# Attention kernel: sampled row maxima of two query blocks in one matmul, sampled keys copied by VectorE, maxima in three parts over three PSUM buffers

## The chip, the cores and the metric

The kernel runs on one core of one Trainium2 chip. The metric is the device time of one execution in microseconds; the median of three runs of the kernel before is 3913.04 us.

## The reference

One transformer layer on x of shape (4, 2048, 256): `x + attention(ln(x)) + ffn(ln(x))`. The attention has 16 heads of 16 values. Its score adds a plain dot product and a "helical" part: the head's queries and keys are projected to 32 pairs, each pair is normalised to length one, and pairs are multiplied and summed.

```python
q_hel = einsum('bshd,hed->bshe', qh, Whel) + bhel      # 64 values per token and head
qn, kn = l2norm of each pair of q_hel, k_hel           # then a fixed reordering of the pairs
helical = einsum('bhpsc,bhptc->bhst', qn, kn) / 32
dot = einsum('bshd,bthd->bhst', qh, kh) / 4
attn = softmax(0.5 * dot + 0.5 * helical, axis=-1)
out = einsum('bhst,bthd->bshd', attn, vh)              # then @ Wo.T + bo
```

The FFN part has a shared expert and eight routed ones with the two best kept for each token.

## The kernel before

Three phases follow each other. `tokens` (the first 641 us) does the layer norm, the projections, the router and the FFN, and writes queries, keys and values of each head to memory (QS, KS, VS), each query and key as a high and a low part. `attention` runs over 64 heads (4 batches times 16). `project` multiplies by Wo and adds the FFN part.

In `attention` a head n goes through TensorE (PE) in two halves g = 0 and g = 1. In a half there are 16 scores (`score`, k = 0 to 15): each makes 128 keys by 1024 queries with four matmuls of 512 columns, into one of three PSUM buffers in turn (buffer 0, 1, 2, of two banks each). ScalarE (ACT) takes the exponential of each (line 806). Then `weigh` multiplies the half's probabilities with the values (64 matmuls of 512 columns with 32 columns of weights). All of it is one in-order queue per engine.

The next head is prepared between these. `helical(n + 1, e)`, e = 0 to 7, are eight single matmuls that project queries (e = 0 to 3) and keys (e = 4 to 7), all through one PSUM bank, `ps_h`. VectorE (DVE) copies each result out (`take`, line 965) before the next matmul may write it: `helical` number e waits for `hel_out` of the one before. Helicals 4 to 7 of head n + 1 stand behind the scores k = 1, 3, 5, 7 of g = 0, helicals 0 to 3 of head n + 2 behind those of g = 1. DVE's work for a head is a list in fixed order, which is quoted here because the change adds to it:

```python
take(n + 1, 4)
square_rough(n + 1, Q)
take(n + 1, 5)
ratio(n + 1, Q)
take(n + 1, 6)
newton(n + 1, Q)
take(n + 1, 7)
unit(n + 1, Q)
```

A bound for the softmax is taken from sampled maxima (`maxima`, line 899): each of 16 blocks of 128 queries is multiplied with 128 sampled keys (the first 8 of each 128), in 16 matmuls of 128 columns over 48 rows, between the scores and `weigh` of g = 0. They read the key and query rows that SyncE (SP) loads with `load_rows` (lines 714 to 722), and write score buffers 1 and 2. DVE reduces each buffer (line 1018); the result is turned by a small matmul (`turn_maxima`, line 907) behind the scores of g = 1 and goes back into the rows as a shift.

SP's queue for a head is: `load_rows(n + 1)` (four transfers), `load_src(n + 2, Q)`, `load_v`, `load_src(n + 2, K)`, `load_hel_w`, the placing of the normalised rows, `load_shift`, `store_o(n - 1)`. `every_key=True` is a second version that runs only if a flag says that the sampled bound failed; it is not executed here.

Of the kernel before, what the change touches and what calls it, by code (L numbers as in the profile page):

```python
# [29 lines left out]
WCOLS = W1_COL + NX * FH  # L30
GROWS = 6 * D + 2
B2_ROWS = 3 * (NE + 2)
# [588 lines left out]
def attention(nc, a, every_key):  # L621

    run = "again_" if every_key else ""
    with ExitStack() as ctx:
# [34 lines left out]

        const_ready, hel_w_in = sem("att_const_ready"), sem("hel_w_in")  # L660
        src_in, rows_in = [sem("q_src_in"), sem("k_src_in")], [sem("rows_in0"), sem("rows_in1")]
        v_in, o_stored = [sem("v_in0"), sem("v_in1")], [sem("o_stored0"), sem("o_stored1")]
# [30 lines left out]
        with nc.Block() as block:  # L693

            @block.sync
            def _(sp):
                def load_src(n, w):

                    rows = (a["QS"], a["KS"])[w][bass.ds(n, 1)]
                    for parity in range(2):  # L700
                        r, at = 3 * D * parity, parity * HALF
                        sp.dma_start(src[w][r:r + 2 * D, :].bitcast(F32),
                                     rows.rearrange("o a d t -> (o a d) t")[:, at:at + HALF]).then_inc(src_in[w], 16)
                        sp.dma_start(src[w][r + 2 * D:r + 3 * D, :].bitcast(F32),
                                     rows[:, 0].rearrange("o d t -> (o d) t")[:, at:at + HALF]).then_inc(src_in[w], 16)

# [40 lines left out]
                load_hel_w(0)  # L747
                load_src(0, Q)
                load_src(0, K)
# [4 lines left out]
                load_src(1, Q)  # L754
                load_src(1, K)
                load_v(1, 1)
# [4 lines left out]
                def pair(i, first, last):  # L761
                    for s in range(2):
                        n = i * 2 + s
                        more = not (last and s == 1)
                        if more:
                            wait(sp, scores_ready, n * PER_HEAD)
                            load_rows(n + 1, 1 - s)
                        if not last:
                            sp.wait_ge(hel_ready, (n + 1) * NHEL + NHEL // 2)
                            load_src(n + 2, Q)  # L770
                        if not last:
                            sp.wait_ge(v_ones_ready, n + 1)
                            load_v(n + 2, s)
                            sp.wait_ge(hel_ready, (n + 2) * NHEL)
                            load_src(n + 2, K)
# [16 lines left out]
            @block.gpsimd  # L792
            def _(pool):
                pool.memset(size[:, :], 0.0)
                pool.memset(ones_col[:, :], 1.0)
                pool.memset(log_shift[:, :], LOG_SHIFT).then_inc(const_ready, 1)

# [47 lines left out]
            def _(pe):  # L845
# [23 lines left out]

                def helical(h, e):  # L870
                    w, chunk, mine = HELICAL[e]
                    if chunk == mine == 0:
                        pe.wait_ge(src_in[w], (h + 1) * SRC_IN)
                        if w == Q:
                            pe.wait_ge(hel_w_in, (h + 1) * 16)
                            if every_key:
                                wait(pe, max_taken, h * MAX_PARTS)
                        else:
                            wait(pe, shift_done, h)
                    wait(pe, hel_out, h * NHEL + e)  # L880
                    pe.matmul(ps_h, hel_w[:, mine, :], src[w][:, chunk * 512:(chunk + 1) * 512], start=True, stop=True).then_inc(hel_ready, 1)  # L881

                def maxima(h, s, uses, part):

                    if part == 0:
                        pe.wait_ge(rows_in[s], uses * ROWS_IN)
                        if every_key:
                            pe.wait_ge(hel_out, (h + 1) * NHEL)
                    q, k = rows_b[Q][s][HX:HX + 3 * D, :], rows_b[K][s][HX:HX + 3 * D, :]
                    if every_key:  # L890
                        blk, grp = part // KEY_GROUPS, part % KEY_GROUPS
# [17 lines left out]
                for e in range(NHEL):  # L909
                    helical(0, e)  # L910
                for part in range(MAX_PARTS):
# [3 lines left out]
                for e in range(NHEL // 2):  # L915
                    helical(1, e)
                pe.wait_ge(max_taken, MAX_PARTS)

                def pair(i, first, last):
                    for s in range(2):  # L920
                        n = i * 2 + s
                        more = not (last and s == 1)
                        for g in range(NG):
# [3 lines left out]
                            for k in range(HALVES):  # L927
# [3 lines left out]
                                if more and g == 0 and k % 2 and k < NHEL:  # L931
                                    helical(n + 1, NHEL // 2 + k // 2)
                                if not last and g == 1 and k % 2 and k < NHEL:
                                    helical(n + 2, k // 2)
# [17 lines left out]
            def _(dve):  # L952
                for w in BOTH:
                    dve.memset(src[w][6 * D:GROWS, :].bitcast(F32), 1.0)
                for s in range(2):
# [52 lines left out]

                def take_maxima(h, part):
                    if every_key:  # L1010
                        for p in range(MAX_PARTS if part == 0 else 0):
                            dve.wait_ge(max_ready, h * MAX_PARTS + p + 1)
                            at = p // KEY_GROUPS
                            dve.tensor_reduce(row_max[:, p % KEY_GROUPS, at:at + 1], ps_h, AX.X, ALU.max).then_inc(max_taken, 1)
                    else:
                        half = TB // 2
                        dve.wait_ge(max_ready, h * MAX_PARTS + part + 1)
                        dve.tensor_reduce(row_max[:, 0, part * half:(part + 1) * half],  # L1018
                                          ps_s[:, SPARE[part], :].rearrange("p (r t) -> p r t", r=half), AX.X, ALU.max).then_inc(max_taken, 1)

# [70 lines left out]
                def pair(i, first, last):  # L1091
                    for s in range(2):
# [5 lines left out]
                        if more:  # L1098
                            copy_v(n + 1, 1 - s, i + 1 + s)
                            take(n + 1, 4)  # L1100
                            square_rough(n + 1, Q)
                            take(n + 1, 5)
                            ratio(n + 1, Q)
                            take(n + 1, 6)
# [185 lines left out]
```

## Time and profile before

| | |
|---|---|
| median of 3 runs | 3913.04 us (3907.19 to 3913.25) |
| the profiled execution | 3905.92 us, span 3904.1 us, mean granted clock 0.986 |
| TensorE matmul busy | 3759.5 us, 96% of the span |
| VectorE busy | 2823.8 us, 72% |
| ScalarE busy | 2575.6 us, 66% |
| SP's DMA queue | 455.79 MB, 50.0% of 16 DMA engines |

Starts and durations are in microseconds, and an engine's busy time is the union of its instructions. Matmuls are pipelined: each is shown with its latency, and consecutive ones overlap, so what one of them costs is the distance between two starts. The views' row `out<-in` names the written and the read tiles. "SPq" is SP issuing a DMA; its duration is that of the issue, and the landing is told apart.

### The profile page before, as it was taken

The page shows a single profiled execution, that of the slowest core. Times are in us where ns is not written, and L with a number is a line of the kernel's source. Part 1 is how long each engine was busy: PE and PEld are TensorE (multiplying, and loading weights), DVE is VectorE, ACT ScalarE, POOL GpSimd, SP SyncE. Part 2 cuts the span into 40 slices and gives each one's busy share as a digit, 9 for nine tenths or more (in the row PEclk, how much of TensorE's full clock was granted, in tenths as well). Part 3 has the DMA queues.
Part 4 walks back from the last instruction along what each step waited for, and adds up shares of the span by engine and source line. Part 5 has one row for each costly group of instructions (what it writes and reads, how often), then busy time and mean ns, then how long its engine had stood idle before and what let it go on. Part 6 is the DMA issues. An engine that isn't in the chain of part 4 may idle for free. (4 is left out here: it accounts for less than half of the span.)

```text
span 3904.1 us, 62883 instructions
## 1 busy us (share of the span) xinstructions
PE 3759.5 (96%) x21986; PEld 2699.3 (69%) x21986; DVE 2823.8 (72%) x3688; ACT 2575.6 (66%) x2790; POOL 110.2 (3%) x61
## 2 busy tenths in 40 slices
PE   7999996799999999999999999999999999999986
PEld 6888885566666666666666666666666666666655
DVE  7776765777777777777777777777777777777732
ACT  4454442577777777777777777777777777777750
POOL 1211110000000000000000000000000000000000
PEclk9999997899999999999999999999999999999998
DMA  6645443545444544445555555454454555555418
GB/s 213 197 144 162 145 152 89 119 108 107 107 107 107 107 107 107 107 108 109 110 110 110 110 109 108 107 107 107 107 107 107 110 110 110 109 108 109 106 42 261
DMA packets 289742, 465.28 MB, mean 119 GB/s; under 512 B 66516, under 2 KB 155378, under 8 KB 279290
## 3 DMA queue, kind: packets, MB, share of 16 engines
q1 hardware_dynamic: 281210, 455.79, 50.0%
q10 hardware_dynamic: 8448, 8.39, 0.6%
q8 instruction: 50, 0.82, 0.1%
q14 instruction: 34, 0.28, 0.0%
HBM read 179.49 MB, written 82.18 MB: 67 GB/s over the span
## 5 line engine op out<-in xcount | busy, mean ns | idle before, releaser
L806 ACT ACTIVATE sb_probs<-ps_attention 128x1024 f32<-128x1024 f32 x2048 | 1970.6, 1028 | 800.4 <-PE ps_attention L854 730.6
L854 PE MATMUL ps_attention<-sb_qa,sb_ka 128*128 128x512 f32 x4096 | 1302.7, 399 | 5.9 <-DMA sb_qb<-sb_shift_lo 5.9
L854 PE MATMUL ps_attention<-sb_qb,sb_kb 114*128 114x512 f32 x4096 | 1289.4, 396 | 0.0
L854 PEld LDWEIGHTS ps_attention<-sb_qa,sb_ka 128*128 128x128 f32 x4096 | 767.0, 190 | 281.9 <-issue 112.8
L866 PE MATMUL ps_attention<-sb_probs,sb_v_ones 128*32 128x512 f32 x8192 | 916.2, 593 | 0.0
L854 PEld LDWEIGHTS ps_attention<-sb_qb,sb_kb 114*128 114x128 f32 x4096 | 776.2, 189 | 180.9
L866 PEld LDWEIGHTS ps_attention<-sb_probs,sb_v_ones 128*32 128x32 f32 x8192 | 355.0, 110 | 450.6 <-issue 271.8
L965 DVE COPY sb_q_own<-ps_attention 128x512 f32<-128x512 f32 x128 | 88.0, 688 | 249.7 <-PE ps_attention L881 249.7
L1071 DVE RECIPROCAL sb_o_sum<-sb_o_sum 128x512 f32<-128x512 f32 x64 | 214.6, 3353 | 2.2
L284 ACT ACTIVATE sb_hid<-ps_tokens,sb_b_sb 128x512 f32<-128x512 f32 x144 | 99.3, 690 | 112.5 <-PE ps_tokens L348 109.8
L348 PE MATMUL ps_tokens<-sb_xt_hi,sb_w_hi 128*128 128x512 f32 x416 | 166.7, 401 | 5.5 <-DVE sb_xt_lo L463 2.4
L1018 DVE TENSOR_REDUCE sb_row_max<-ps_attention 128x8 f32<-128x1024 f32 x128 | 150.8, 1220 | 22.3 <-PE ps_attention L899 22.3
L348 PE MATMUL ps_tokens<-sb_xt_lo,sb_w_hi 128*128 128x512 f32 x416 | 164.9, 396 | 0.0
L348 PE MATMUL ps_tokens<-sb_xt_hi,sb_w_lo 128*128 128x512 f32 x416 | 164.8, 396 | 0.0
L373 PE MATMUL ps_tokens<-sb_w_hi,sb_hid_hi 128*128 128x256 f32 x576 | 163.6, 284 | 0.0
L377 PE MATMUL ps_tokens<-sb_w_hi,sb_hid_lo 128*128 128x256 f32 x576 | 162.8, 283 | 0.8 <-DVE sb_hid_lo L501 0.8
L374 PE MATMUL ps_tokens<-sb_w_lo,sb_hid_hi 128*128 128x256 f32 x576 | 162.5, 282 | 0.0
L1030 DVE TENSOR_SCALAR sb_shift_hi<-ps_attention 16x128 fp32r<-16x128 f32 x64 | 17.8, 279 | 185.1 <-PE ps_attention L907 185.1
L965 DVE COPY sb_q_mate<-ps_attention 128x512 f32<-128x512 f32 x128 | 88.5, 692 | 85.7 <-PE ps_attention L881 85.7
L1058 DVE COPY sb_o_sb<-ps_attention 128x512 f32<-128x512 f32 x64 | 44.3, 692 | 141.4 <-PE ps_attention L866 141.4
L881 PE MATMUL ps_attention<-sb_q_src,sb_hel_w 98*128 98x512 f32 x256 | 104.6, 408 | 40.9 <-DMA sb_q_src<-QS 15.9
L899 PEld LDWEIGHTS ps_attention<-sb_kb,sb_qb 48*128 48x128 f32 x1024 | 120.5, 190 | 23.5 <-issue 23.5
(132 smaller groups left out, 4288.5 us busy)
## 6 DMA issues: line engine op xcount, KB each, us to landing
sb_ka<-sb_k_high SPq DMA_DIRECT2D x256, 256.0 KB, 4.3
sb_gate_b<-GS SPq DMA_DIRECT2D x32, 1024.0 KB, 6.3
sb_qa<-sb_q_high SPq DMA_DIRECT2D x128, 256.0 KB, 3.6
sb_qa<-sb_q_low SPq DMA_DIRECT2D x128, 256.0 KB, 4.7
sb_qb<-sb_q_high SPq DMA_DIRECT2D x128, 256.0 KB, 5.3
sb_kb<-sb_k_low SPq DMA_DIRECT2D x128, 256.0 KB, 5.3
sb_q_src<-QS SPq DMA_DIRECT2D x128, 128.0 KB, 5.5
sb_k_src<-KS SPq DMA_DIRECT2D x128, 128.0 KB, 2.5
```

The costliest lines, as they stand in the source:

```text
L348: mm = pe.matmul(out, lhs[l](c), rhs[r](c), start=(k == 0), stop=(k == len(terms) - 1))
L373: pe.matmul(out, hid_hi[:, e, s * P:(s + 1) * P], w2_hi[:, e, :], start=False, stop=False)
L374: pe.matmul(out, hid_hi[:, e, s * P:(s + 1) * P], w2_lo[:, e, :], start=False, stop=False)
L377: mm = pe.matmul(out, hid_lo[:, e, s * P:(s + 1) * P], w2_hi[:, e, :], start=False, stop=(e == NX - 1))
L806: act.activation(probs[:, tb % GROUP, half * HALF:(half + 1) * HALF], ps_s[:, BUF[k], :], ACT.Exp, scale=0.125).then_inc(exp_done, 1)
L854: mm = pe.matmul(ps_s[:, BUF[k], c * 512:(c + 1) * 512], rows[K][s][0:depth, tb * P:(tb + 1) * P], rows[Q][s][0:depth, at:at + 512], start ...
L866: mm = pe.matmul(ps_o[32 * c:32 * c + 32, :], v_ones[:, s, V_SLOT[tb], :], probs[:, tb % GROUP, c * 512:(c + 1) * 512], start=(tb == 0), s ...
L881: pe.matmul(ps_h, hel_w[:, mine, :], src[w][:, chunk * 512:(chunk + 1) * 512], start=True, stop=True).then_inc(hel_ready, 1)
L899: mm = pe.matmul(ps_s[:, SPARE[part], r * P:(r + 1) * P], q[:, blk * P:(blk + 1) * P], sample, start=True, stop=True)
L965: dve.tensor_copy(dst[:, :].rearrange("p (q i) -> p q i", q=2)[:, :, chunk * 256:(chunk + 1) * 256], ps_h.rearrange("p (i q) -> p q i", q= ...
L1018: dve.tensor_reduce(row_max[:, 0, part * half:(part + 1) * half], ps_s[:, SPARE[part], :].rearrange("p (r t) -> p r t", r=half), AX.X, ALU ...
L1071: dve.reciprocal(o_sum[:, :], o_sum[:, :]).then_inc(o_step, 1)
```

## The change

The queries of helical projection, `q_src`, are now held for two heads, and serve the maxima too. `q_src` has in rows 0 to 47 the three parts of queries 0 to 1023 and in rows 64 to 111 those of queries 1024 to 2047. A new tile `k_sample` has the 128 sampled keys twice, block-diagonally: rows 0 to 47 with columns 0 to 127, and rows 64 to 111 with columns 128 to 255. So one matmul of 256 columns over 112 rows gives the products of two query blocks with the sampled keys, and 8 matmuls replace 16. DVE makes `k_sample` with two copies (`sample`), placed between `take(n + 1, 5)` and `ratio(n + 1, Q)`. The maxima go in three parts: 2 matmuls into `ps_h`, 4 into score buffer 1, 2 into half of score buffer 2; each part is reduced by one instruction.

```diff
-GROWS = 6 * D + 2
+PAR_ROW = 4 * D
+GROWS = PAR_ROW + 3 * D
...
-        src = [sb(f"{w}_src", [GROWS, HALF], F32R) for w in "qk"]
+        q_src = [sb(f"q_src{s}", [GROWS, HALF], F32R) for s in range(2)]
+        k_src = sb("k_src", [GROWS, HALF], F32R)
+        k_sample = None if every_key else sb("k_sample", [GROWS, 2 * P], F32R)
...
-        SPARE_NEXT = {min(k for k in range(HALVES) if BUF[k] == buf): part for part, buf in enumerate(SPARE)}
-        MAX_PARTS = TB * KEY_GROUPS if every_key else 2
+        SPARE_NEXT = {min(k for k in range(HALVES) if BUF[k] == buf): part for part, buf in enumerate(SPARE, 1)}
+        SAMPLE_PARTS = [(ps_h, 0, 2), (ps_s[:, SPARE[0], :], 2, 4), (ps_s[:, SPARE[1], 0:512], 6, 2)]
+        MAX_PARTS = TB * KEY_GROUPS if every_key else len(SAMPLE_PARTS)
...
 # SP
-                            sp.wait_ge(hel_ready, (n + 1) * NHEL + NHEL // 2)
-                            load_src(n + 2, Q)
+                            sp.wait_ge(max_ready, (n + 1) * MAX_PARTS)
+                            load_src(n + 2, Q, s)
...
 # PE, helical
+                                wait(pe, max_taken, (h - 1) * MAX_PARTS + 1)
...
 # PE, maxima
                     if part == 0:
-                        pe.wait_ge(rows_in[s], uses * ROWS_IN)
...
+                            pe.wait_ge(sample_ready, h + 1)
+                            pe.wait_ge(hel_out, (h + 1) * NHEL)
...
-                        sample = k.rearrange("r (b t) -> r b t", b=TB)[:, :, 0:P // TB]
-                        for r in range(TB // 2):
-                            blk = part * (TB // 2) + r
-                            mm = pe.matmul(ps_s[:, SPARE[part], r * P:(r + 1) * P], q[:, blk * P:(blk + 1) * P], sample,
-                                           start=True, stop=True)
+                        bank, first_blk, blks = SAMPLE_PARTS[part]
+                        for r in range(blks):
+                            blk = first_blk + r
+                            mm = pe.matmul(bank[:, r * 2 * P:(r + 1) * 2 * P], q_src[s][:, blk * P:(blk + 1) * P],
+                                           k_sample[:, :], start=True, stop=True)
...
-                                    if not every_key:
-                                        pe.wait_ge(exp_done, n * PER_HEAD + SPARE_LAST[part] + 1)
+                                    if part and not every_key:
+                                        pe.wait_ge(exp_done, n * PER_HEAD + SPARE_LAST[part - 1] + 1)
...
 # DVE
-                for w in BOTH:
-                    dve.memset(src[w][6 * D:GROWS, :].bitcast(F32), 1.0)
+                for src in (*q_src, k_src):
+                    dve.memset(src[2 * D:PAR_ROW, :].bitcast(F32), 1.0)
...
+                def sample(h, s, uses):
+                    dve.wait_ge(rows_in[s], uses * ROWS_IN)
+                    keys = rows_b[K][s][HX:HX + 3 * D, :].rearrange("r (b t) -> r b t", b=TB)[:, :, 0:P // TB]
+                    for parity in range(2):
+                        r = PAR_ROW * parity
+                        last = dve.tensor_copy(k_sample[r:r + 3 * D, parity * P:(parity + 1) * P].rearrange("r (b t) -> r b t", b=TB), keys)
+                    last.then_inc(sample_ready, 1)
...
+                            bank, blk, blks = SAMPLE_PARTS[part]
+                            dve.tensor_reduce(row_max[:, 0, :].rearrange("p (q r) -> p r q", q=2)[:, blk:blk + blks, :],
+                                              bank.rearrange("p (r q t) -> p r q t", q=2, t=P), AX.X, ALU.max).then_inc(max_taken, 1)
...
-                take_maxima(0, 0)
-                take_maxima(0, 1)
+                if not every_key:
+                    sample(0, 0, 1)
+                take_maxima(0)
...
                             take(n + 1, 5)
+                            if not every_key:
+                                sample(n + 1, 1 - s, i + 1 + s)
                             ratio(n + 1, Q)
...
-                            take_maxima(n + 1, 0)
-                            take_maxima(n + 1, 1)
+                            take_maxima(n + 1)
```

The helical weights, `hel_w`, have 112 rows instead of 98, zero where no value stands; GpSimd clears `k_sample` once at the start.

## Rows read from the trace of the kernel before

**Rows 1.** The page: the span, and busy time of each engine.

```profile
span 3904.1 us, 62883 instructions
PE 3759.5 (96%) x21986; PEld 2699.3 (69%) x21986; DVE 2823.8 (72%) x3688; ACT 2575.6 (66%) x2790; POOL 110.2 (3%) x61
```

**Rows 2.** Windows, two heads in turn: busy us (x instructions), granted clock, DMA share, GB/s.

```profile
2012.76:2061.01 48.25, 48.25 (x283) 33.03 (x282) 36.89 (x41) 36.27 (x37) 0.00 (x0) 1.00 0.50 109
2061.01:2109.27 48.26, 48.26 (x284) 33.04 (x283) 36.89 (x41) 34.99 (x36) 0.00 (x0) 1.00 0.51 108
```

**Rows 3.** Waits between 1000 and 3700 us (56 heads): total, times, longest.

```profile
ACT sb_probs L806 <- PE ps_attention L854: 640.0, 112, 6.9
```

**Rows 4.** Timeline of PE (start, duration): attention's lead-in, then the head from 2012.76.

```profile
674.25 3.67 PE L899 MATMUL ps_attention<-sb_kb,sb_qb 48*128 48x128 f32 x16
...
697.84 0.80 PE L881 MATMUL ps_attention<-sb_q_src,sb_hel_w 98*128 98x512 f32 x1 [0.79 <-DVE sb_q_own L965]
...
2012.76 0.73 PE L854 MATMUL ps_attention<-sb_qa,sb_ka 128*128 128x512 f32 x2
...
2021.02 0.40 PE L881 MATMUL ps_attention<-sb_k_src,sb_hel_w 98*128 98x512 f32 x1
...
2028.82 2.00 PE L899 MATMUL ps_attention<-sb_kb,sb_qb 48*128 48x128 f32 x16
2030.75 7.07 PE L866 MATMUL ps_attention<-sb_probs,sb_v_ones 128*32 128x512 f32 x64
...
2039.73 0.40 PE L881 MATMUL ps_attention<-sb_q_src,sb_hel_w 98*128 98x512 f32 x1
```

**Rows 5.** Timeline of PE in `tokens`: first and last of 12 back-to-back matmuls.

```profile
256.42 0.28 PE L374 MATMUL ps_tokens<-sb_w_lo,sb_hid_hi 128*128 128x256 f32 x1
...
257.73 0.28 PE L373 MATMUL ps_tokens<-sb_w_hi,sb_hid_hi 128*128 128x256 f32 x1
```

**Rows 6.** Timeline of DVE: lead-in, then the head from 2012.76.

```profile
642.49 0.91 DVE L954 MEMSET sb_k_src<- 2x1024 f32 x1 [0.16 <-issue]
...
659.71 0.29 DVE L1037 COPY sb_v_ones<-sb_v_raw 128x256 f32<-128x256 f32 x1 [11.36 <-DMA sb_v_raw<-VS]
...
679.35 2.35 DVE L1018 TENSOR_REDUCE sb_row_max<-ps_attention 128x8 f32<-128x1024 f32 x2
...
2015.07 0.28 DVE L1037 COPY sb_v_ones<-sb_v_raw 128x256 f32<-128x256 f32 x1
2015.27 0.68 DVE L965 COPY sb_k_own<-ps_attention 128x512 f32<-128x512 f32 x1
...
2017.26 0.69 DVE L965 COPY sb_k_mate<-ps_attention 128x512 f32<-128x512 f32 x1 [0.17 <-PE ps_attention L881]
2017.87 1.22 DVE L990 TENSOR_TENSOR sb_q_work<-sb_q_work,sb_q_mate 128x1024 f32<-128x1024 f32 x1
2019.36 0.69 DVE L965 COPY sb_k_own<-ps_attention 128x512 f32<-128x512 f32 x1 [0.28 <-PE ps_attention L881]
...
2029.97 2.36 DVE L1018 TENSOR_REDUCE sb_row_max<-ps_attention 128x8 f32<-128x1024 f32 x2 [0.35 <-PE ps_attention L899]
...
2040.16 0.69 DVE L965 COPY sb_q_own<-ps_attention 128x512 f32<-128x512 f32 x1 [3.98 <-PE ps_attention L881]
```

**Rows 7.** Timeline of SP: a load of the lead-in, key rows issued for two heads.

```profile
654.27 0.42 SPq L712 DMA_DIRECT2D sb_v_raw<-VS  x1
...
2013.13 0.83 SPq L722 DMA_DIRECT2D sb_kb<-KS  x2
...
2061.73 0.83 SPq L722 DMA_DIRECT2D sb_kb<-KS  x2
```

**Rows 8.** DMA issues, 1000 to 3700 us: KB each, median us from issue to landing.

```profile
sb_kb<-KS SPq DMA_DIRECT2D x56, 256.0 KB, 5.8
```

**Rows 9.** DMA issues around 654.3 us, the same columns.

```profile
sb_v_raw<-VS SPq DMA_DIRECT2D x1, 128.0 KB, 5.3
```

**Rows 10.** Timeline of ACT in the head from 2012.76.

```profile
2013.99 15.96 ACT L806 ACTIVATE sb_probs<-ps_attention 128x1024 f32<-128x1024 f32 x16 [5.16 <-PE ps_attention L854]
```

More of the change, by code:

```diff
@@ L696, in _, with load_src @@
             def _(sp):
-                def load_src(n, w):
+                def load_src(n, w, s):
+                    src = q_src[s] if w == Q else k_src
+                    landed = q_src_in[s] if w == Q else k_src_in
                     rows = (a["QS"], a["KS"])[w][bass.ds(n, 1)]
                     for parity in range(2):
[L701 to L705, printed above, removed]
+                        r, at = PAR_ROW * parity, parity * HALF
+                        sp.dma_start(src[r:r + 2 * D, :].bitcast(F32),
+                                     rows.rearrange("o a d t -> (o a d) t")[:, at:at + HALF]).then_inc(landed, 16)
+                        sp.dma_start(src[r + 2 * D:r + 3 * D, :].bitcast(F32),
+                                     rows[:, 0].rearrange("o d t -> (o d) t")[:, at:at + HALF]).then_inc(landed, 16)
                 def load_hel_w(n):
@@ L747, in _ @@
                 load_hel_w(0)
-                load_src(0, Q)
-                load_src(0, K)
+                load_src(0, Q, 0)
+                load_src(0, K, 0)
                 load_rows(0, 0)
@@ L753, in _ @@
                 load_hel_w(1)
-                load_src(1, Q)
-                load_src(1, K)
+                load_src(1, Q, 1)
+                load_src(1, K, 1)
                 load_v(1, 1)
@@ L774, in pair @@
                             sp.wait_ge(hel_ready, (n + 2) * NHEL)
-                            load_src(n + 2, K)
+                            load_src(n + 2, K, s)
                             load_hel_w(n + 2)
@@ L795, in _ @@
                 pool.memset(ones_col[:, :], 1.0)
+                if not every_key:
+                    pool.memset(k_sample[:, :].bitcast(F32), 0.0)
                 pool.memset(log_shift[:, :], LOG_SHIFT).then_inc(const_ready, 1)
@@ L868, in weigh, with helical @@
                     mm.then_inc(pv_done, 1)
-                def helical(h, e):
+                def helical(h, e, s, uses):
                     w, chunk, mine = HELICAL[e]
+                    src = q_src[s] if w == Q else k_src
                     if chunk == mine == 0:
-                        pe.wait_ge(src_in[w], (h + 1) * SRC_IN)
                         if w == Q:
+                            pe.wait_ge(q_src_in[s], uses * SRC_IN)
                             pe.wait_ge(hel_w_in, (h + 1) * 16)
@@ L909, in _ @@
                 for e in range(NHEL):
-                    helical(0, e)
+                    helical(0, e, 0, 1)
                 for part in range(MAX_PARTS):
@@ L915, in _ @@
                 for e in range(NHEL // 2):
-                    helical(1, e)
+                    helical(1, e, 1, 1)
                 pe.wait_ge(max_taken, MAX_PARTS)
@@ L1007, in split, with take_maxima @@
                     dve.tensor_tensor(low[w][:, :], own[w][:, :], high[w][:, :].bitcast(F32), ALU.subtract).then_inc(low_ready, 1)
[L1009 to L1016, printed above, removed]
-                        dve.wait_ge(max_ready, h * MAX_PARTS + part + 1)
-                        dve.tensor_reduce(row_max[:, 0, part * half:(part + 1) * half],
-                                          ps_s[:, SPARE[part], :].rearrange("p (r t) -> p r t", r=half), AX.X, ALU.max).then_inc(max_taken, 1)
+                def sample(h, s, uses):
[5 more added lines that the diff above has]
+                    last.then_inc(sample_ready, 1)
+                def take_maxima(h):
+                    for part in range(MAX_PARTS):
+                        dve.wait_ge(max_ready, h * MAX_PARTS + part + 1)
+                        if every_key:
+                            at = part // KEY_GROUPS
+                            dve.tensor_reduce(row_max[:, part % KEY_GROUPS, at:at + 1], ps_h, AX.X, ALU.max).then_inc(max_taken, 1)
+                        else:
+                            bank, blk, blks = SAMPLE_PARTS[part]
+                            dve.tensor_reduce(row_max[:, 0, :].rearrange("p (q r) -> p r q", q=2)[:, blk:blk + blks, :],
+                                              bank.rearrange("p (r q t) -> p r q t", q=2, t=P), AX.X, ALU.max).then_inc(max_taken, 1)
                 def best_of_maxima(h):
@@ L1102, in pair @@
                             take(n + 1, 5)
+                            if not every_key:
+                                sample(n + 1, 1 - s, i + 1 + s)
                             ratio(n + 1, Q)
@@ L1261 @@
         for k in range(3):
-            r = (3 * parity + k) * D
+            r = PAR_ROW * parity + k * D
             hel_w[r:r + D, :, :, :, parity, :] = whel
-    hel_w[6 * D:, :] = bhel[None, :, :, :, None, :]
+    hel_w[3 * D:3 * D + 2, :] = bhel[None, :, :, :, None, :]
     low_row = np.zeros((GROWS, 1), f)
-    for r in (2 * D, 5 * D):
+    for r in (2 * D, PAR_ROW + 2 * D):
         low_row[r:r + D] = -1.0
-    low_row[6 * D + 1] = -1.0
+    low_row[3 * D + 1] = -1.0
     b2 = np.concatenate([g("ffn_rb2"), g("ffn_sb2")[None], g("attn_bo")[None]])
```

16 lines of the change are left out of this document (10 added, 6 removed).

## The prediction

> **What bounds the kernel now.** I read the page first: TensorE is busy for 3759.5 of 3904.1 us, VectorE for 2823.8, ScalarE for 2575.6 [rows 1]. A busy TensorE need not be at its limit, so I went on to the windows of two heads. Each head takes 48.25 us, TensorE has no idle time in it, the granted clock is 1.00 (the 2.4 GHz level), VectorE is busy for 36.9 us and ScalarE for 35 to 36 [rows 2]. The waits say the same from the other side: ScalarE waits 640 us in 56 heads, 11.4 us in each, for scores [rows 3]. So what leaves TensorE's queue shortens the head one for one, and what makes TensorE stand lengthens it one for one. VectorE's 11 idle microseconds are not spread evenly, though. Where it copies the helical results it has 0.17 to 0.28 us of idle time in a step [rows 6], and there the reader should look.
>
> **The TensorE block gets shorter.** The 16 sampled matmuls start at 2028.82, and `weigh` starts at 2030.75: 1.93 us [rows 4]. The row of the 16 is 2.00 us long and the last one takes about 0.28 of it, as those of `tokens` do [rows 5], so 15 distances take 1.72, about 0.115 each, with a longer first one. The new matmuls have 256 columns. `tokens` has such, of the same type and each with its own weights: 12 of them start between 256.42 and 257.73, 0.119 apart [rows 5]. A sampled matmul thus costs about the same with 128 or with 256 columns, and half of them go. Eight matmuls have 7 distances: 0.83 us, and 0.05 for the longer first, 0.88. The block shrinks by 1.72 - 0.88 = 0.84 us. Depth 112 instead of 48 costs nothing that the rows show: the scores of depth 128 and 114 have one pace. Bounds: 0.70, if a 256-column matmul costs 0.135 here, and 0.90, if 0.112. In 63 heads (the first one is prepared in the lead-in): 52.9 us, bounds 44 and 57.
>
> The Trainium skill ("TensorE: Matmul & The Clock Gate", Back-to-back issue gap) has a rule that speaks against this gain. It gives the isolated start-to-start distance as the column count plus some six cycles, 134 cycles for 128 columns and 262 for 256. By that, an estimate from this page, 16 times 134 against 8 times 262 cycles saves 0.02 us. The trace disagrees: 0.115 us for 128 columns is about twice that figure, 0.119 for 256 columns is close to it.
>
> **No new wait inside the block.** Part 0 needs `hel_out` of all eight helicals and `sample_ready`, both old by then (below). Part 1 writes score buffer 1 and needs exponential 13, part 2 needs number 14. ScalarE's 16 exponentials end at 2029.95 and are about 0.93 apart at the end, as the scores are, each a microsecond long [rows 10], so 14 ends at about 2029.0; part 2 would start at 2028.82 + 0.05 + 6 x 0.12 = 2029.6.
>
> **VectorE gets a wait for a DMA where it has no slack.** This is the other half of the sum. Before, TensorE waited for the key rows at 2028.8. Now VectorE waits for them in `sample`, behind take 5, which ends at 2017.95 [rows 6]. SP issues the two key loads at 2013.13, together 0.83 us; the second starts at about 2013.59, and the median from issue to landing is 5.8 us [rows 7, 8]. It lands at 2019.4, 6.63 us after the head's start at 2012.76 [rows 4]. In the next head, which begins at 2061.01 [rows 2], the same issue stands at 2061.73 [rows 7]: 0.72 after the start instead of 0.37, as SP turns its loop round there. Landing is then 7.0 us after the start. The mean is 6.83. VectorE is ready for `sample` at 5.19, so it stands for about 1.6 us, with `ratio`, take 6, `newton` and take 7 queued behind.
>
> TensorE waits for one of these. Helical 7 stands at 8.26 us (2021.02) [rows 4] and may write `ps_h` only after take 6. From the landing on, step by step:
> - waking up: a DMA issued at 654.27 landed 5.3 later, at 659.6, and the copy that waited for it began at 659.71 [rows 6, 7, 9]: 0.1;
> - two copies of 48 partitions x 128 values. The trace has 128 x 256 values in 0.28 us, with the next instruction 0.20 behind its start [rows 6]. I take 0.15 each, 0.30 together; bounds 0.1 and 0.3 each (half of that copy's distance, and a full duration without overlap);
> - `ratio` lasts 1.22 and the next one starts 0.08 before its end, as behind other independent instructions: 1.14;
> - take 6: 0.69;
> - release of TensorE: 0.05. In the lead-in the helical at 697.84 had 0.79 us of idle TensorE before it, in which the copy of the one before lies [rows 4]; a copy takes 0.69 [rows 6], and 0.10 is left for two hand-overs.
>
> Together 2.28 us, so helical 7 starts at 6.83 + 2.28 = 9.11 instead of 8.26, and TensorE stands for 0.85 us. With the copies at their bounds it is 0.75 to 1.15. For 62 heads (I leave out the first, whose start is still held up by the lead-in): 52.7 us, bounds 46 and 71.
>
> For the copies the skill ("VectorE: DVE Perf Modes", Mode 2x_2P) says that a single-source fp32 copy within SBUF takes two elements per cycle. 0.28 us for 256 values agrees, and nothing else hangs on it.
>
> **Behind that stall the delay is absorbed.** VectorE is late by about 1.4 us after take 7, comes to the reduces at about 18.3 us after the head's start instead of 16.9, and three reduces of 512, 1024 and 512 columns take about 0.1 more than two of 1024, which take 2.36. Its next obligation is the first helical of g = 1, before which it idles for 3.98 us [rows 6]; 2 us of that go. TensorE's scores of g = 1, which need buffers 1 and 2 back, start behind 7 us of `weigh` [rows 4]. If that cover were gone, the 2 us would be TensorE's, over 100 us in all. SP's `load_src(n + 2, Q)` changes its condition, but both the old and the new one are met when SP comes there, so its four DMAs and everything behind them stay in place; the later `load_src(n + 2, K)` and the placing of queries move with the stall and have over 10 us. The rows' issue follows the turn of the maxima, VectorE's `normalise` and `store_o`, all tied to the end of g = 1, so the landing keeps its place relative to the head. 14 more rows of helical weights in a DMA of 98 KB are hidden.
>
> **Lead-in.** One memset more, 0.91 + 0.16 us, before the first loads: 1.1 us. And the first head's maxima ran under VectorE's work there (674.25 to 677.9, reduces from 679.35 [rows 4, 6]); now they start behind `sample`, which stands directly ahead of the reduces. Their tail shows: estimated 1.1 us. GpSimd's clearing is hidden. Together 2.2 us.
>
> **The sum.** -52.9 + 52.7 + 2.2 = +2.0 us against the profiled execution's own 3905.9 us (its span of 3904.1 and 1.8 around it): 3907.9. The median of the runs is 7.1 us above that execution, so the forecast for the median is 3915.
>
> **Rivals.**
> 1. *The wait is hidden, the gain stays.* If the rows land by about 6.0 us (8.26 - 2.28), TensorE never stands: 3913 - 52.9 + 2.2 = 3862. For it: the first of the loads lands earlier, and the landing is a DMA matter that a little less traffic could move. Against it: the median of 56 landings is 0.6 to 1.0 us too late, and the requests are unchanged. It decides from 0.5 us of earlier landing on, half the gain. 0.10.
> 2. *The wait costs more than the block saves.* Later landings, or copies of 0.3 us each: each 0.1 us is 6 us. At the copies' upper bound (0.30 us a head more) +19 us, with landings 0.3 later +38: 3932 to 3951. For it: strided runs of 8 values that the trace does not show. 0.16.
> 3. *The block does not shrink*, by the column rule above: what it would do here is leave 2048 columns at their old price, and only the stall is left: 3913 + 52.7 + 2.2 = 3968. Rows 4 and 5 speak against it. 0.03.
> 4. *The forecast*: stall and gain cancel within about 0.15 us a head, 3903 to 3930. 0.71.
>
> **Numbers.** Differences under 0.2% (8 us, 0.12 us a head) are about what a measurement of this kernel can't tell from no change. Of the forecast's 0.71 I give 0.44 to same, 0.19 to slower, since the sum stands above zero and the copies' bounds are lopsided upward, and 0.08 to faster. With rivals: faster 0.18, same 0.44, slower 0.38. The range, 3893 to 3941, holds the forecast's case, bounds of the copies, and part of rival 2; outside are rivals 1 and 3 and the upper end of 2.
>
> **What will show it.** The eight matmuls start about 0.12 apart and the block about 1.1 us long. VectorE's first sample copy released by the DMA of the key rows, 6.6 or 7.0 us after the head's start. Helical 7 with 0.5 to 1.3 us of idle TensorE before it, released by take 6, and alternating between heads. The head stays at 48.2 to 48.4 us. I am wrong if TensorE is idle elsewhere, ahead of the maxima's second or third part say, if the landing moved with the change, or if a matmul over 112 rows and 256 columns has another price than the one of `tokens`.

## The result and the profile after

The changed kernel takes 3924.88 us (median of 6 runs, 3922.71 to 3927.18), the kernel before 3911.77 us (6 runs, 3907.19 to 3913.25). The ratio is 1.0032, 95% interval 1.0022 to 1.0042: slower by 13.1 us. The page of the profiled execution (3926.14 us):

```profile
span 3924.3 us, 62356 instructions
PE 3715.2 (95%) x21474; PEld 2646.8 (67%) x21474; DVE 2845.4 (73%) x3881; ACT 2582.0 (66%) x2790; POOL 110.4 (3%) x62
```

TensorE is busy for 44 us less than in [rows 1], and the span is longer: something now keeps TensorE idle. The windows of two heads in turn show how long (columns as in [rows 2]):

```profile
2212.65:2260.97 48.32, 47.53 (x275) 32.19 (x274) 37.21 (x44) 36.38 (x37) 0.00 (x0) 1.00 0.51 109
2260.97:2309.84 48.87, 47.54 (x276) 32.19 (x275) 37.22 (x44) 35.09 (x36) 0.00 (x0) 1.00 0.50 107
```

A head took 48.25 us in [rows 2] with TensorE never idle. Now it takes 48.32 and 48.87, with 0.8 and 1.3 us idle. The clock is the same 1.00. The mean over 58 heads is 48.46 us, 0.21 more than before. The timeline of PE in the first of these heads has both halves of the change:

```profile
2212.65 0.73 PE L862 MATMUL ps_attention<-sb_qa,sb_ka 128*128 128x512 f32 x2
...
2218.82 0.40 PE L893 MATMUL ps_attention<-sb_k_src,sb_hel_w 112*128 112x512 f32 x1
...
2221.87 0.50 PE L893 MATMUL ps_attention<-sb_k_src,sb_hel_w 112*128 112x512 f32 x1 [0.79 <-DVE sb_k_own L980]
2222.21 0.63 PE L862 MATMUL ps_attention<-sb_qa,sb_ka 128*128 128x512 f32 x2
...
2229.68 1.12 PE L914 MATMUL ps_attention<-sb_k_sample,sb_q_src 112*128 112x256 f32 x8
2230.73 1.49 PE L874 MATMUL ps_attention<-sb_probs,sb_v_ones 128*32 128x512 f32 x12
```

From the first sampled matmul to `weigh` it is 1.05 us, for 1.93 in [rows 4], and the block begins 0.10 us closer behind the scores (a later run shows it). Helical 7, the last L893, starts at 9.22 us after the head's start, not at 8.26, and waits for VectorE's copy L980, which is take 6. (The row's idle time, 0.79, counts from the modelled end of the matmul before; the start moved by 0.96.) The next score comes 0.34 behind it, where 0.23 is the pace of the scores. DVE's timeline in the same head says what take 6 waited for:

```profile
2217.15 0.69 DVE L980 COPY sb_k_mate<-ps_attention 128x512 f32<-128x512 f32 x1 [0.17 <-PE ps_attention L893]
2219.50 0.46 DVE L1029 CAST sb_k_sample<-sb_kb 48x128 fp32r<-48x128 f32 x2 [1.66 <-DMA sb_kb<-KS]
2219.99 1.23 DVE L1005 TENSOR_TENSOR sb_q_work<-sb_q_work,sb_q_mate 128x1024 f32<-128x1024 f32 x1
2221.13 0.68 DVE L980 COPY sb_k_own<-ps_attention 128x512 f32<-128x512 f32 x1
```

Take 5, 1.66 us of nothing until the key rows have landed, two copies, `ratio`, take 6. SP issued the loads at the same place as in [rows 7], and the median landing is 6.0 us instead of the 5.8 of [rows 8]:

```profile
2213.02 0.83 SPq L728 DMA_DIRECT2D sb_kb<-KS  x2
```
```profile
sb_kb<-KS SPq DMA_DIRECT2D x56, 256.0 KB, 6.0
```

The waits between 1000 and 3700 us (56 heads) have rows that did not exist before:

```profile
DVE sb_k_sample L1029 <- DMA sb_kb<-KS: 100.2, 56, 2.2
PEld ps_attention L893 <- DVE sb_k_own L980: 76.0, 56, 1.8
PE ps_attention L893 <- DVE sb_k_own L980: 51.6, 56, 1.4
```

VectorE waits in every head, 1.8 us on average. VectorE has over 10 idle microseconds in a head; the harm is done by what is queued behind the wait.

### The profile page after: what moved, and what is told of

Its sections match the earlier page's. It is cut to its first block and busy times, and to the rows that moved or that the text cites. A ratio compares the mean times of both kernels' runs of the same rounds, so it can differ in the third digit from the quotient of the medians.

```text
span 3924.3 us, 62356 instructions
## 1 busy us (share of the span) xinstructions
PE 3715.2 (95%) x21474; PEld 2646.8 (67%) x21474; DVE 2845.4 (73%) x3881; ACT 2582.0 (66%) x2790; POOL 110.4 (3%) x62
## 5 line engine op out<-in xcount | busy, mean ns | idle before, releaser
L980 DVE COPY sb_q_own<-ps_attention 128x512 f32<-128x512 f32 x128 | 87.9, 687 | 184.6 <-PE ps_attention L893 184.6
L893 PE MATMUL ps_attention<-sb_k_src,sb_hel_w 112*128 112x512 f32 x256 | 109.6, 428 | 61.8 <-DVE sb_k_own L980 60.2
L374 PE MATMUL ps_tokens<-sb_w_hi,sb_hid_hi 128*128 128x256 f32 x576 | 163.6, 284 | 0.0
L1040 DVE TENSOR_REDUCE sb_row_max<-ps_attention 128x4 f32<-128x512 f32 (+1 forms) x192 | 154.5, 860 | 1.1 <-PE ps_attention L914 1.1
L980 DVE COPY sb_q_mate<-ps_attention 128x512 f32<-128x512 f32 x128 | 88.5, 691 | 85.8 <-PE ps_attention L893 85.8
L893 PE MATMUL ps_attention<-sb_q_src,sb_hel_w 112*128 112x512 f32 x256 | 104.6, 409 | 42.8 <-DMA sb_q_src<-QS 17.6
```

The costliest lines, as they stand in the source:

```text
L374: pe.matmul(out, hid_hi[:, e, s * P:(s + 1) * P], w2_hi[:, e, :], start=False, stop=False)
L893: pe.matmul(ps_h, hel_w[:, mine, :], src[:, chunk * 512:(chunk + 1) * 512], start=True, stop=True).then_inc(hel_ready, 1)
L980: dve.tensor_copy(dst[:, :].rearrange("p (q i) -> p q i", q=2)[:, :, chunk * 256:(chunk + 1) * 256], ps_h.rearrange("p (i q) -> p q i", q= ...
L1040: dve.tensor_reduce(row_max[:, 0, :].rearrange("p (q r) -> p r q", q=2)[:, blk:blk + blks, :], bank.rearrange("p (r q t) -> p r q t", q=2, ...
```

## The experiments

Eleven kernels ran. Theory: the block gained about 1 us a head, and VectorE's wait for the key rows plus the two copies, ahead of take 6, took more than that back through helical 7. Rivals: the copies alone, the three parts, the new memory layout, or a stall that would only move elsewhere. "Helical 7 at" is its start after the head's start, a mean over 58 heads, for the two kinds of head in turn where they differ (as in [rows 7] SP's loads are 0.36 us later in one kind).

### The sample later in VectorE's list

```diff
                             take(n + 1, 5)
-                            if not every_key:
-                                sample(n + 1, 1 - s, i + 1 + s)
...
                             split(n + 1, Q)
+                            if not every_key:
+                                sample(n + 1, 1 - s, i + 1 + s)
```

> The sampled keys are copied behind split(n + 1, Q) instead of behind take 5; nothing else differs from the changed kernel. Wait theory (VectorE's wait for the key rows and the copies stand ahead of take 6, which helical 7 needs): helical 7 is back at 8.26 us after the head's start, the head takes 47.27 us as the first head of the changed kernel that had no such wait (its window is 47.26), and the kernel 3925 - 61 x 1.19 = about 3852. Rival (the copies or the three parts cost their time wherever they stand): the head keeps at least 0.49 us of it, 47.75 us, 3882. Second rival (the stall only moves to the maxima): head near 48.4, 3920.

3852.88 us (4 runs), ratio to before 0.9849 (0.9833 to 0.9865). Helical 7 is at 8.26 in both kinds, and the head takes 47.26 us. In the windows TensorE is never idle:

```profile
2228.44:2275.70 47.26, 47.26 (x276) 32.26 (x275) 37.40 (x44) 35.10 (x36) 0.00 (x0) 1.00 0.52 110
```

The copies, the three parts and the new layout are all there, VectorE is as busy as in the changed kernel, and no stall has moved to another place; both rivals fall. The place of one line is worth 72 us.

How little further down is enough, the next one asks: `sample` directly behind take 6 instead of take 5.

> The changed kernel with sample one place later in VectorE's list: behind take 6 instead of behind take 5, so with the same wait for the same rows and the same copies, but behind the one copy that helical 7 needs. Wait theory: VectorE reaches sample at about 7.2 us, the rows land at 6.8 and 7.1, helical 7 stays at 8.26, head 47.26, kernel 3853 as with sample far later. Rival (any wait or 0.5 us of copies among the takes costs TensorE time): head 47.7 or more, over 3880.

3853.96 us, ratio 0.9848 (0.9831 to 0.9864), helical 7 at 8.26, head 47.26. `sample` starts at 7.32, when the rows have nearly always landed: the waits have this row for it in 56 heads.

```profile
DVE sb_k_sample L1029 <- DMA sb_kb<-KS: 0.2, 1, 0.2
```

### The wait and the copies apart

The wait stays behind take 5, the copies go behind `split`:

```diff
                             take(n + 1, 5)
-                            if not every_key:
-                                sample(n + 1, 1 - s, i + 1 + s)
+                            dve.wait_ge(rows_in[1 - s], (i + 1 + s) * ROWS_IN)
...
                             split(n + 1, Q)
+                            if not every_key:
+                                sample(n + 1, 1 - s, i + 1 + s)
```

> VectorE waits for the key rows behind take 5 as in the changed kernel, but copies them only behind split(n + 1, Q). Wait theory: the stall before helical 7 loses exactly the two copies' 0.49 us, so helical 7 at 8.75 and 8.98 us in the two kinds of head, head 47.97 us, kernel about 3895. Rival (the copies are the cost, the wait for the DMA is hidden): helical 7 at 8.26, head 47.27, about 3852.

3889.77 us, ratio 0.9948 (0.9932 to 0.9965). Helical 7 at 8.61 and 8.91, head 47.86. That is 0.6 us a head above the 47.26 without the wait, and 0.6 below the 48.46 with wait and copies: half and half. Helical 7 is 0.14 and 0.07 us earlier than expected, and the rows landed 0.15 and 0.07 earlier (6.70 and 7.01 us), so 0.11 of the second 0.6 is the landing and 0.49 the copies.

Two further copies of the same form behind those of `sample`:

```diff
                         last = dve.tensor_copy(k_sample[r:r + 3 * D, parity * P:(parity + 1) * P].rearrange("r (b t) -> r b t", b=TB), keys)
+                    for parity in range(2):
+                        r = PAR_ROW * parity
+                        last = dve.tensor_copy(abs_o[r:r + 3 * D, parity * P:(parity + 1) * P].bitcast(F32R).rearrange("r (b t) -> r b t", b=TB), keys)
                     last.then_inc(sample_ready, 1)
```

> The changed kernel with two more copies of the same size and form behind the two of sample (into abs_o, which is free then). Wait theory: each copy is 0.245 us on the way from the landing to helical 7, so helical 7 at 9.73 and 9.96 instead of 9.24 and 9.47, head 48.46 + 0.49 = 48.95, kernel about 3955. Rival (the stall is the landing alone, copies are covered): 48.46, 3925.

3954.87 us, ratio 1.0110 (1.0093 to 1.0127), 30 us more than the changed kernel. Helical 7 at 9.63 and 9.89, head 48.89. Two copies more cost 0.43 us a head (0.40 without one head of 50.77 us) with landings 0.07 earlier, so about 0.24 each.

The kernel before with that wait alone:

```diff
                             take(n + 1, 5)
+                            dve.wait_ge(rows_in[1 - s], (i + 1 + s) * ROWS_IN)
                             ratio(n + 1, Q)
```

> The kernel before, with VectorE waiting for the four row loads behind take 5 and no other edit. Wait theory: from landing to helical 7 it takes 1.90 us (2.40 measured in the changed kernel less the copies), landings at 6.58 and 7.06, so helical 7 at 8.48 and 8.96 instead of 8.26, with 0.1 for the restart 0.56 us a head: head 48.81, kernel 3912 + 35 = 3947. Rival (the loss of the change comes from the maxima block, the copies or memory traffic, not from this wait): 48.25, 3912. If the later landing of the changed kernel (6.85 for 6.58 in every second head) comes from the stall itself, it shows here too.

3948.35 us, ratio 1.0093 (1.0076 to 1.0110). Helical 7 at 8.50 and 8.94, head 48.82: a wait that does no work costs 37 us. The row is the same as in the changed kernel, with `ratio` as the one that waits:

```profile
DVE sb_q_work L990 <- DMA sb_kb<-KS: 92.2, 56, 2.2
```

### The same place, with the keys loaded first

The wait can also be removed at its other end. The key rows are issued ahead of the query rows and have a semaphore of their own; `sample` stays behind take 5.

```diff
-                    for dst, rows in ((qb[HX:HX + 2 * D, :], q.rearrange("o a d t -> (o a d) t")),
-                                      (qb[HX + 2 * D:HX + 3 * D, :], q[:, 0].rearrange("o d t -> (o d) t")),
-                                      (kb[HX:HX + D, :], k[:, 0].rearrange("o d t -> (o d) t")),
-                                      (kb[HX + D:HX + 3 * D, :], k.rearrange("o a d t -> (o a d) t"))):
+                    for dst, rows, landed in ((kb[HX:HX + D, :], ..., key_rows_in), (kb[HX + D:HX + 3 * D, :], ..., key_rows_in),
+                                              (qb[HX:HX + 2 * D, :], ..., rows_in), (qb[HX + 2 * D:HX + 3 * D, :], ..., rows_in)):
...
 # PE, maxima
+                        pe.wait_ge(rows_in[s], uses * 32)
...
 # DVE
-                    dve.wait_ge(rows_in[s], uses * ROWS_IN)
+                    dve.wait_ge(key_rows_in[s], uses * 32)
```

> The changed kernel with the key rows loaded ahead of the query rows, on a semaphore of their own, and sample where the change put it (behind take 5) waiting for the keys alone. Wait theory: the keys now land about 4.5 and 4.8 us after the head's start, before VectorE is ready at 5.19, so only the copies are left; helical 7 could start at 7.5 and stays at 8.26: head 47.27, kernel about 3852. Rival (copies cost): 47.75, about 3882. If the keys land no earlier in second place than in fourth: 48.4, 3920.

3851.26 us, ratio 0.9847 (0.9831 to 0.9864). The keys land at 3.9 and 4.2 us (4.5 and 4.8 were expected), before VectorE is ready; `sample` starts at 5.22, helical 7 is at 8.26, the head takes 47.26. So neither the place nor the copies cost anything if the data is there.

### The block: three parts, depth, columns

The maxima in two parts of four matmuls in score buffers 1 and 2, as in the kernel before, with its waits of TensorE for two parts; `sample` behind `split`:

```diff
-        SAMPLE_PARTS = [(ps_h, 0, 2), (ps_s[:, SPARE[0], :], 2, 4), (ps_s[:, SPARE[1], 0:512], 6, 2)]
+        SAMPLE_PARTS = [(ps_s[:, SPARE[0], :], 0, 4), (ps_s[:, SPARE[1], :], 4, 4)]
...
```

> The kernel with sample behind split(n + 1, Q), and the maxima in two parts of four matmuls in score buffers 1 and 2 as before, instead of three parts over ps_h and both. If the three parts do nothing for the time: head 47.26, 3853. If the 0.09 us that the block now starts earlier come from part 0 in ps_h, which waits for no exponential: 47.35, 3858. Rival (the parts matter because exponential 14 would hold up the second part): 47.4 or more.

3852.93 us, ratio 0.9845 (0.9829 to 0.9862), head 47.26 with the block at 15.96, as with three parts (3852.88). The three parts do nothing for the time.

Each matmul of 256 columns cut into two of 128 with the same deep weights, `sample` behind `split`:

```diff
-                            mm = pe.matmul(bank[:, r * 2 * P:(r + 1) * 2 * P], q_src[s][:, blk * P:(blk + 1) * P],
-                                           k_sample[:, :], start=True, stop=True)
+                            for c in range(2):
+                                mm = pe.matmul(bank[:, (2 * r + c) * P:(2 * r + c + 1) * P], q_src[s][:, blk * P:(blk + 1) * P],
+                                               k_sample[:, c * P:(c + 1) * P], start=True, stop=True)
```

> The kernel with sample behind split(n + 1, Q), with each sampled matmul of 256 columns cut into two of 128 columns with the same weights of 112 rows: 16 weight loads and 16 matmuls as before the change, but deep ones. If a sampled matmul costs about the same with 128 or 256 columns, as the sum of the prediction had it: 0.112 each, block 1.93 us, head 48.14, 3907. If the 0.112 of before came from the shallow weights (48 rows in the upper partitions), loaded only when the matmul before was done: 0.06 to 0.08 each, block 1.1 to 1.4 us, head 47.3 to 47.6, 3856 to 3876.

3902.89 us (10 runs), ratio 0.9974 (0.9965 to 0.9984), head 48.04. The timeline of PE:

```profile
2219.95 1.90 PE L915 MATMUL ps_attention<-sb_k_sample,sb_q_src 112*128 112x128 f32 x16
2221.78 3.64 PE L874 MATMUL ps_attention<-sb_probs,sb_v_ones 128*32 128x512 f32 x32
```

The block is 1.83 us. Back to back the matmuls are 0.11 apart again, so deep weights don't make a matmul of 128 columns cheaper. Two things differ from [rows 4], once in a block: it starts 15.96 us after the head's start (2203.99), as with 256 deep columns, not 16.06; and its first distance is 0.06 us and not 0.16, which takes the block from 1.93 to 1.83. So this run divides the gain: with as many matmuls as before but the new form of their operands the head goes from 48.25 to 48.04 us, and half as many matmuls take it from 48.04 to 47.26. Of the 0.99 us, 0.21 are the form and 0.78 the halving. In the kernel before, the engine's weight loader has this row among its waits, 0.37 us in each head:

```profile
PEld ps_attention L899 <- issue: 20.5, 56, 0.4
```

Its first load for the block starts together with the first matmul there. In the changed kernel there is no such row, and the first load starts 0.23 us ahead of its matmul. Whether the 48 rows of weights, their place in rows 64 to 111 or the keys read in runs of 8 make this is not separated: the three changed together.

The kernel before with its shallow matmuls widened (12 of 16 sample 256 columns; the second half of each result is overwritten by the next matmul, so the maxima are over other keys than before):

```diff
-                        sample = k.rearrange("r (b t) -> r b t", b=TB)[:, :, 0:P // TB]
+                        sample = k.rearrange("r (b t) -> r b t", b=TB)[:, :, 0:2 * P // TB]
...
-                            mm = pe.matmul(ps_s[:, SPARE[part], r * P:(r + 1) * P], q[:, blk * P:(blk + 1) * P], sample,
+                            wide = 2 if r % 4 < 3 else 1
+                            mm = pe.matmul(ps_s[:, SPARE[part], r * P:(r + wide) * P], q[:, blk * P:(blk + 1) * P], sample[:, 0:TB // 2 * wide],
```

> The kernel before with its sampled matmuls of 48 rows widened from 128 to 256 columns (14 of 16; the second half of each result is overwritten by the next one, so other keys are sampled than in the kernel before; the last of four stays narrow where a bank ends, so 12 of 16 are wide). If a narrow one is paid for something that does not depend on its columns: 0.12 each, block about 2.0 us, head 48.3, 3918. If shallow weights are loaded only behind the matmul before: 0.166 each, block about 2.6, head 48.9, 3953.

3918.07 us (8 runs), ratio 1.0014 (1.0004 to 1.0025), head 48.35:

```profile
2226.62 2.11 PE L900 MATMUL ps_attention<-sb_kb,sb_qb 48*128 48x256 f32 x16
2228.65 3.21 PE L866 MATMUL ps_attention<-sb_probs,sb_v_ones 128*32 128x512 f32 x28
```

The block is 2.03 us for 1.93: 1536 columns more cost 0.10 us. (Single distances next to a narrow matmul are 0.06 and 0.17 us, so the block's length is what counts here.) A matmul with weights of its own costs nearly the same with 128 and with 256 columns, 0.11 and 0.12 us, whether shallow or deep.

### The later landing

In every second head the rows of the changed kernel land at 6.85 us instead of 6.58. The source and weight layout of the change, with one query tile, in the kernel before with the wait:

```diff
-GROWS = 6 * D + 2
+PAR_ROW = 4 * D
+GROWS = PAR_ROW + 3 * D
...
-                        r, at = 3 * D * parity, parity * HALF
+                        r, at = PAR_ROW * parity, parity * HALF
...
```

> The kernel before with the wait behind take 5, and the source tiles and helical weights in the layout of the change (parity 1 in rows 64 to 111, 112 rows of weights), but with one query source tile as before. It asks why the rows land at 6.85 us in every second head of the changed kernel instead of at 6.58 (and at 6.70 to 6.79 in every variant of it, stalled or not, but at 6.59 with the wait alone). If the layout makes it: 6.75, helical 7 at 8.66. If the second query tile or the sampled matmuls make it: 6.59 and 8.50 as with the wait alone, 3948.

Landing at 6.68 in that kind of head (6.59 with the wait alone), helical 7 at 8.59, head 48.86; 3946.72 us in 2 runs, against 3948.35 for the wait alone. That is 0.09 of the 0.26 us, between the two cases expected, and with a standard error of 0.05 on such a difference it does not show that the layout does anything. The variants of the changed kernel lie between 6.70 and 6.85, stalled or not. What makes the later landing stays open.

### The fastest version

`sample` behind `split`, and the lead-in mended:

```diff
                 for w in BOTH:
                     takes(0, w)
+                    if w == K and not every_key:
+                        sample(0, 0, 1)
                     norm(0, w)
-                if not every_key:
-                    sample(0, 0, 1)
...
-                for src in (*q_src, k_src):
+                for src in (q_src[0], k_src):
...
                 dve.memset(v_ones[:, :, :, D:D + 1], 1.0).then_inc(const_ready, 1)
+                dve.memset(q_src[1][2 * D:PAR_ROW, :].bitcast(F32), 1.0)
```

> The kernel with sample behind split(n + 1, Q), and the lead-in mended: the third memset of VectorE goes behind the signal that starts the first loads, and the first head's sample stands ahead of its key norm, so that its maxima run under VectorE's work again. In the changed kernel the first reduce's result is 3.6 us later after the lead-in's start than before (43.9 for 40.3). If 1.07 of that are the memset and the rest the uncovered maxima: 41.2 us or less, and the kernel 2.7 us faster than with sample behind split alone, about 3850. If the lead-in was late for another reason: 43.9 and 3853.

3849.81 us (5 runs, 3846.67 to 3853.64), ratio to before 0.9840 (0.9826 to 0.9853). The first head's maxima are reduced 41.5 us after the lead-in's start, for 44.0 in the changed kernel and 40.3 before. That is 0.3 more than expected: VectorE's first copy, which waits for the first loads, starts 0.6 us later than before, and the sample's two copies add 0.5. The median moved by 3.1 us against `sample` behind `split` alone, inside the spread of the runs, so only the profile shows this part. The change is worth 1.6% once its sample stands where nothing waits.

## Why the prediction held in mechanism and missed in size

It said 3915, range 3893 to 3941, and gave no measurable change the highest chance, 0.44 (slower 0.38). Measured was 3924.9, 0.32% slower, which by the prediction's own line of 0.2% is slower and not the case it gave most. Of +13.1 us the sum had +2.0.

Two misses partly cancel. The stall was 0.35 us a head larger than forecast (22 us in 62 heads), the gain on TensorE 0.15 us larger (9 us in 63). That the time stayed inside the range is in part luck.

- **TensorE bounds the kernel, one for one: right.** Heads of 47.26, 47.86, 48.04, 48.46, 48.82 and 48.89 us go with 3853, 3890, 3903, 3925, 3948 and 3955 us.
- **The block: right in the main, too small.** 0.84 us was forecast, from a price for a matmul that doesn't depend on its columns. The halving alone brought 0.78 (48.04 to 47.26). A further 0.21 came from the form of the operands, to which the prediction gave nothing ("Depth 112 instead of 48 costs nothing"): 0.10 in the block's first distance, which was 0.16 and is no longer the longer one, and 0.10 in the block's beginning. So the block shrank by 0.88 (1.93 to 1.05) and the head lost 0.99 us (48.25 to 47.26); that 0.88 is so near to 0.84 is two misses that cancel.
- **The column rule of the rival: wrong here.** The cut halves give the block 1.83 us with the same columns and 1.05 in half as many matmuls. In the table of the Trainium skill ("TensorE: Matmul & The Clock Gate", Back-to-back issue gap) 134 and 262 cycles for 128 and 256 columns are those of isolated matmuls; the same section has 81 ns for 128 columns with a weight load each. The runs show 112 ns and 119 (an estimate from that table: 262 cycles at 2.4 GHz are 109 ns), so for these fp32 operands the measurement decides against both figures for 128 columns.
- **The stall: right place, too small. This is the step that failed, in the sizes of three terms.** Forecast was 0.85 us a head; measured were 1.09 before helical 7 (9.24 and 9.47, mean 9.36, for 8.26) and 0.11 behind it.
  - *The two copies*: 0.30 forecast, 0.49 measured (0.24 from the first to the second, 0.26 to `ratio`). They were taken as 0.15 each from a copy that let the next instruction start 0.08 before its own end [rows 6]. These lasted 0.22 each, more than half of that copy's 0.28 for half of its values, and let nothing overlap. The bounds, 0.1 and 0.3 each, held.
  - *The landing*: 6.83 forecast, 6.96 measured. The prediction's sentence that "the landing keeps its place relative to the head" did not hold: it moved with the change, in one kind of head, which the prediction had named as a sign of being wrong.
  - *The restart*: nothing forecast, 0.11 measured.
  - In return waking up cost 0.02 and not 0.1; `ratio`, take 6 and the release were 1.14, 0.68 and 0.055 for 1.14, 0.69 and 0.05. The sum of the measured chain, 6.96 + 0.02 + 0.49 + 1.14 + 0.68 + 0.06, is 9.35.
- **Alternating between heads: right** (9.24 and 9.47).
- **The delay is absorbed behind the stall: right.** No other wait on TensorE is in the list, and VectorE still idles for 2.9 us (163.6 in 56 heads) before the first helical of g = 1, for 3.98 in [rows 6]. The reduces start 18.29 us after the head's start, 18.3 was forecast; 1.1 us of the cover went, not 2.
- **The lead-in: too small.** The first head's maxima are reduced 3.7 us later instead of 2.2. 1.1 is the memset, as forecast. 0.8 more pass before VectorE's first copy, which waits for the first loads (it starts 20.2 us after the lead-in's start, for 18.3); the forecast did not have this, and its cause is open. The uncovered sample and maxima cost 1.8 instead of 1.1: 0.5 for the copies, and VectorE waits for TensorE, which at the half clock (0.50, the 1.2 GHz level) took 2.08 us for the eight matmuls. The first head has no stall and gave 1.1 of it back.

With the measured terms a head is -0.99 + 1.20 = +0.21 us. Between the first of these heads and the last, 61 later, it is +10.5 us in the trace and not 12.8, as the first of them takes 47.26 us, without a stall, and the next 47.99. What lies before brings +2.7 (2.5 by the lead-in and first head, 0.2 by a later start of `attention`), together the 13 us of the medians. The two profiled executions differ by 20 us, as what follows the last head's start takes 209.6 us for 202.5. In the profiles of the eleven other kernels it takes 204.6 to 208.4, whether they have the change or not, so these 7 us are put down to the single executions: the one of the kernel before is 5.9 us under its median, the other 1.3 above.

In the rivals, the 3932 to 3951 us of rival 2 were counted from 3913 and not from the forecast of 3915; they should be 2 us higher. And that 0.28 us for 256 values "agrees" with two elements per cycle is more than one duration can show; nothing hung on it.

Rival 1, the hidden wait at 3862, was the wrong forecast for this kernel and close to what it becomes (3851 to 3854) when the keys land first or the sample stands two instructions later.

## What to carry to other kernels

A wait on an in-order queue costs what stands behind it, not what it guards: before adding one, list the instructions behind it, find the one another engine waits for, and compare the data's landing with that engine's own time. Two instructions further down, directly behind the copy that TensorE needed, the same wait cost nothing and the change gained 1.5%. A saving of 1 us in 48 on TensorE was lost to a wait of 1.8 us and two short copies on an engine that is idle for almost a quarter of each head.

## What the runs showed of the hardware that was not expected

- A matmul with its own 128-column weights in this fp32 form: 0.112 us apart for 128 columns, 0.12 for 256, 0.233 for 512. In the lead-in, at the 1.2 GHz level, it is 0.213 for 128 and for 256.
- Going from scores (128 and 114 rows of weights) to the block with weights in rows 64 to 111 cost 0.10 us ahead of it (at 16.06 us, with 128 and 256 columns) and 0.10 in its first distance (0.16 and 0.22 us, for 0.06 and 0.12 of the block with 112 rows, which starts at 15.96). Which property of the operands makes it was not separated.
- After the stall on helical 7 the next matmul starts 0.34 us behind it instead of 0.23, in every kernel that had this stall.
- Two copies of 48 x 128 values within SBUF did not overlap (0.24 from start to start, 0.22 long), while a copy followed by one from PSUM did [rows 6].
- VectorE's instruction started 0.02 us after the landing of the DMA that it waited for (mean, 6.87 for 6.85 and 7.10 for 7.08).
